# Mixing chosen sets in fp16 high and low parts, weight tiles in a ring of three, and new orders of work

## What was changed

The sets are scaled by a power of two (found from their largest magnitude in the head, taken out again through `prob`) and held as an fp16 high and an fp16 low part; the weight e is split alike. The mix is three fp16 products (high x high, high x low, low x high) in place of one fp32 product, and the choice is turned by four fp16 matmuls in place of one fp32 transpose. The weight tiles get rings of three buffers of their own (`ec_w`, `qb_w`, `hi_w`, `lo_w`), their steps are dealt anew to the engines, and the orders of loads, head and slot change on every engine.

```diff
-                for h in range(NH):
-                    rows = slice(h * N, (h + 1) * N)
-                    mm = pe.matmul(psM[:, h, :], mix[rows, r, :], sets[rows, t.place, :], start=True, stop=True)
+                for a, b in ((0, 0), (0, 1), (1, 0)):
+                    for h in range(NH):
+                        rows = slice(h * N, (h + 1) * N)
+                        mm = pe.matmul(psM[:, h, :], mix[rows, r, a, :], sets[rows, b, t.place, :],
+                                       start=(a + b == 0), stop=(a == 1))
...
-                pe.transpose(ps_mix, chosen[:, t.place % R2, :], ident[:]).then_inc(mix_turned, 1)
+                for a in range(2):
+                    for h in range(NH):
+                        mm = pe.matmul(ps_mix[h * N:(h + 1) * N, a * P:(a + 1) * P], chosen[:, t.place % R2, a, :],
+                                       ident16[:], start=True, stop=True)
...
+            def sets_maxima():
...
+                dve.tensor_reduce(sets_top[:, 0:1], sets_rows.rearrange("p b c -> p (b c)"), AX.X, ALU.max,
+                                  apply_absolute_value=True).then_inc(sets_max_done, 1)
...
+            def sets_low(g):
...
+                bs = slice(g * B // 2, (g + 1) * B // 2)
+                dve.scalar_tensor_tensor(out=sets[:, 1, bs, :], in0=sets_rows[:, bs, :], scalar=sets_top[:, 2:3],
+                                         in1=sets[:, 0, bs, :], op0=ALU.mult, op1=ALU.subtract).then_inc(sets_low_done, 1)
...
             def choice(t):
...
+                dve.tensor_tensor(e_parts[:, r, 1:2], e2[:, r:r + 1], e_parts[:, r, 0:1],
+                                  ALU.subtract).then_inc(e_low_done, 1)
...
+        W_ON = {
+            "up": ("act", "act", "act", "act", "act", "act", "act", "act"),
+            "magic": ("dve", "dve", "dve", "dve", "dve", "dve", "dve", "dve"),
+            "add": ("dve", "dve", "pool", "pool", "dve", "pool", "dve", "dve"),
+            "round": ("pool", "pool", "dve", "pool", "dve", "pool", "pool", "pool"),
+            "down": ("act", "pool", "act", "act", "act", "act", "act", "act"),
+            "high": ("act", "act", "act", "act", "act", "act", "act", "act"),
+            "low": ("dve", "pool", "dve", "dve", "pool", "dve", "dve", "dve"),
+        }
```

The end of TensorE's head, and its slot:

```diff
             mix_sets(first(2))
-            turn_choice(first(3))
-            mix_sets(first(3))
-            turn_scores(first(4))
             layer(first(0), 0, 0)
             layer(first(0), 0, 1)
+            turn_scores(first(4))
             layer(first(0), 0, 2)
+            turn_x(first(5))
             layer(first(0), 1, 0)
+            scores(first(5))
+            turn_choice(first(3))
             layer(first(0), 1, 1)
             layer(first(0), 1, 2)
+            turn_x(first(6))
+            mix_sets(first(3))
             layer(first(1), 0, 0)
...
             def slot(k, live):
-                if live(1):
-                    scores(k.plus(1))
+                if live(3):
+                    turn_x(k.plus(3))
                 if live(0):
                     mix_sets(k)
                 if live(-2):
                     layer(k.plus(-2), 0, 0)
-                if live(1):
-                    turn_scores(k.plus(1))
+                if live(2):
+                    scores(k.plus(2))
                 if live(-2):
                     layer(k.plus(-2), 0, 1)
+                    layer(k.plus(-2), 1, 0)
                     layer(k.plus(-2), 0, 2)
-                    layer(k.plus(-2), 1, 0)
                     layer(k.plus(-2), 1, 1)
-                if live(2):
-                    turn_x(k.plus(2))
                 if live(1):
                     turn_choice(k.plus(1))
+                if live(2):
+                    turn_scores(k.plus(2))
                 if live(-2):
                     layer(k.plus(-2), 1, 2)
```

More of the change, by code:

```diff
@@ L147, in flamingo_block @@
         top8 = sb("top8", [P, R2, 8], F32)
[L148 to L151, removed]
+        sets = sb("sets", [P, 2, B, HALF], F16)
+        e_parts = sb("e_parts", [P, R2, 2], F16)
+        chosen = sb("chosen", [P, R2, 2, N], F16)
+        mix = sb("mix", [P, R2, 2, P], F16)
         idx8 = sb("idx8", [P, R2, 8], U32)
@@ L217, in flamingo_block, with w_done @@
         wdown_done = sem("wdown_done")
-        w_v_done = sem("w_v_done")
-        w_e_done = sem("w_e_done")
[L221 to L228, removed]
+        W_ON = {
[7 more added lines that the diff above has]
+        }
+        w_sems = {(step, on): sem(f"w_{step}_{on}") for step in W_ON for on in sorted(set(W_ON[step]))}
+        def w_done(step, w):
+            on = W_ON[step][w]
+            return w_sems[step, on], W_ON[step][:w + 1].count(on)
+        w_e_done = sem("w_e_done")
+        w_ht_turned = [sem(f"w_ht_turned{r}") for r in range(R3)]
+        w_lt_turned = [sem(f"w_lt_turned{r}") for r in range(R3)]
         x_loaded = [sem(f"x_loaded{r}") for r in range(R4)]
@@ L243, in flamingo_block @@
         ld_sets = sem("ld_sets")
+        ident16_done = sem("ident16_done")
+        sets_max_done = sem("sets_max_done")
+        sets_max_turned = sem("sets_max_turned")
+        sets_power_done = sem("sets_power_done")
+        sets_power_ready = sem("sets_power_ready")
+        sets_up_done = sem("sets_up_done")
+        sets_high_done = sem("sets_high_done")
+        sets_low_done = sem("sets_low_done")
+        e_high_done = sem("e_high_done")
+        e_low_done = sem("e_low_done")
         top8_done = sem("top8_done")
@@ L338, in w_cols, with w_scale_up_on, w_add_magic_on, w_rounded_on @@
             return slice(w * KB, (w + 1) * KB)
[L340 to L348, removed]
+        def w_scale_up_on(eng, w):
+            eng.wait_ge(wup_done, group_of(w) + 1)
+            eng.tensor_tensor(blocks(w_rows[:, w, :]), blocks(w_rows[:, w, :]), wide(w_up[:, w_cols(w)]),
+                              ALU.mult).then_inc(w_done("up", w)[0], 1)
+        def w_add_magic_on(eng, w):
+            eng.wait_ge(*w_done("magic", w))
+            eng.tensor_tensor(w_rows[:, w, :], w_rows[:, w, :], ec_w[:, w % R3, :].bitcast(BF16),
+                              ALU.add).then_inc(w_done("add", w)[0], 1)
+        def w_rounded_on(eng, w):
+            eng.wait_ge(*w_done("add", w))
+            if w >= R3:
+                eng.wait_ge(*w_done("down", w - R3))
+            eng.tensor_tensor(qb_w[:, w % R3, :], w_rows[:, w, :], ec_w[:, w % R3, :].bitcast(BF16),
+                              ALU.subtract).then_inc(w_done("round", w)[0], 1)
+        def w_dequantise_on(eng, w):
+            eng.wait_ge(wdown_done, w // HB + 1)
+            eng.wait_ge(*w_done("round", w))
+            eng.tensor_tensor(blocks(w_rows[:, w, :]), blocks(qb_w[:, w % R3, :]), wide(w_down[:, w_cols(w)]),
+                              ALU.mult).then_inc(w_done("down", w)[0], 1)
+        def wait_for_high(eng, w):
+            eng.wait_ge(*w_done("down", w))
+            if w >= R3:
+                wait_w_turned(eng, w_ht_turned, w - R3)
+                eng.wait_ge(*w_done("low", w - R3))
+        def w_low_on(eng, w):
+            eng.wait_ge(*w_done("high", w))
+            if w >= R3:
+                wait_w_turned(eng, w_lt_turned, w - R3)
+            eng.tensor_tensor(lo_w[:, w % R3, :], w_rows[:, w, :], hi_w[:, w % R3, :],
+                              ALU.subtract).then_inc(w_done("low", w)[0], 1)
         def first(t):
@@ L374, in load_x, with load_wq, load_sets @@
                 sp.dma_start(xs[:, t.place, :], x[t.place, bass.ds(row_of(t), P), :]).then_inc(x_loaded[t.place], 16)
-            for w in range(HB):
-                load_w(w)
-            for c in range(WQ_CHUNKS):
+            def load_wq(c):
                 ks = slice(c * KB // WQ_CHUNKS, (c + 1) * KB // WQ_CHUNKS)
                 sp.dma_start(wq_rows[:, ks, :], w_q.rearrange("(k p) d -> p k d", p=P)[:, ks, :]).then_inc(ld_wq[c], 16)
-            for w in range(HB, OB):
-                load_w(w)
-            load_x(first(0))
-            for h in range(NH):
-                sp.dma_start(sets[h * N:(h + 1) * N],
+            def load_sets(h):
+                sp.dma_start(sets_rows[h * N:(h + 1) * N],
                              ctx_sets.rearrange("b n d -> n b d")[:, :, h * HALF:(h + 1) * HALF]).then_inc(ld_sets, 16)
-            load_x(first(1))
-            for m in range(2, R4):
-                load_x(first(m))
             def reload(t):
@@ L434, in store @@
                                  x1[:, t.place, :]).then_inc(out_stored[t.place], 16)
+            load_w(0)
+            load_w(1)
+            load_w(2)
+            load_w(3)
+            load_w(4)
+            load_x(first(0))
+            load_w(5)
+            load_w(6)
+            load_wq(0)
+            load_sets(0)
+            load_w(7)
+            load_wq(1)
+            load_x(first(1))
+            load_wq(2)
+            load_wq(3)
             turn_w_high(0)
+            turn_w_high(1)
+            load_x(first(2))
+            load_sets(1)
```

(231 more changed lines are left out.)

201 lines of the change are left out of this document (99 added, 102 removed).

## What the kernel has to compute

```python
# attention over sets
q = layernorm(x) @ W_q.T + b_q
scores = q @ desc_router.T / sqrt(1024)          # 64 sets, those not named masked
weights = softmax(top 2 of scores)               # two sets for each token
x = x + tanh(g_xattn) * (weights @ set_states)   # "the mix", fp32
# feed-forward
xd = per_token_dequant(layernorm(x))             # blocks of 128, rounded to fp8 e4m3 and back
wd = per_block_dequant(weight)                   # blocks of 128 x 128, the same
x = x + tanh(g_ffn) * (xd @ wd.T).astype(bfloat16)
```

## The kernel as it stood

| | before |
|---|---|
| time, median of 3 | 519.15 us |
| profiled execution | 518.73 us |
| its span in the profile | 516.9 us |
| TensorE (PE) busy | 468.9 us, 91% |
| VectorE (DVE) busy | 383.0 us, 74% |
| ScalarE (ACT) busy | 351.1 us, 68% |
| GpSimd (POOL) busy | 257.0 us, 50% |
| first feed-forward matmul starts | 89.95 us |
| granted PE clock, 50 to 75 us | 0.57 |

### Profiler output for the unedited kernel

How to read it: one execution, slowest core, us unless ns; L and a number is a source line. 1 busy time by engine, 2 the same in 40 slices (tenths; PEclk the granted TensorE clock), 3 DMA queues, 4 the chain that set the end, 5 groups by cost and what they waited for, 6 DMA issues and landing times.

```text
span 516.9 us, 8257 instructions
## 1 busy us (share of the span) xinstructions
PE 468.9 (91%) x2580; PEld 239.3 (46%) x2580; DVE 383.0 (74%) x930; ACT 351.1 (68%) x718; POOL 257.0 (50%) x196
## 2 busy tenths in 40 slices
PE   1774545999999999999999999999999999999996
PEld 1262332445554555445555555555555455544442
DVE  4998999667787777777777777777777877777621
ACT  2758886376777777777677776777677776777731
POOL 6796874444444444444444444444444444444430
PEclk9978656899999999999999999999999999999999
DMA  8991657367666666666777666677666666644664
GB/s 293 409 235 21 141 125 140 83 164 162 154 156 125 160 142 147 156 154 149 162 162 162 151 153 150 156 162 162 162 155 155 140 133 145 177 103 106 160 154 122
DMA packets 102247, 80.74 MB, mean 156 GB/s; under 512 B 87308, under 2 KB 87316, under 8 KB 102228
## 3 DMA queue, kind: packets, MB, share of 16 engines
q1 hardware_dynamic: 96624, 63.98, 48.7%
q0 software_dynamic: 4464, 16.25, 16.5%
q10 hardware_dynamic: 1140, 0.28, 0.3%
HBM read 26.50 MB, written 16.78 MB: 84 GB/s over the span
## 4 chain that ended last, share of the span: by engine, by line
PE 82%; DVE 6%; issue 4%; ACT 3%; DMA 2%; POOL 2%; DVEq 1%; SPq 0%; ACTq 0%; POOLq 0%
PE psF L961 61%; PE psG L916 6%; PE psM L945 6%; PE psX L905 5%; PE psF L892 2%; DMA r_rows<-in_L_xattn_desc_router 1%; ACT w_rows L621 1%; POOL xv L539 1%; DVE lo L1107 1%; DVEq L1133 1%; PE psS L856 1%; PE psS L926 1%; PE psM L934 1%; DMA wt<-hi 1%; ACT xt L651 1%
## 5 line engine op out<-in xcount | busy, mean ns | idle before, releaser
L961 PE MATMUL psF<-wt,late 128*128 128x512 f16 x1536 | 345.7, 381 | 0.0
L961 PEld LDWEIGHTS psF<-wt,late 128*128 128x128 f16 x1536 | 148.5, 98 | 186.8 <-issue 23.5
L539 POOL TENSOR_TENSOR xv<-xv,ec 128x1024 f32<-128x1024 f32 x32 | 68.1, 2128 | 175.2 <-DVE ec L1230 175.2
L1186 DVE SCALAR_TENSOR_TENSOR late<-psM,prob,xs 128x1024 f32<-128x1024 f32 x32 | 41.1, 1283 | 57.4 <-PE psM L945 53.1
L621 ACT ACTIVATE xv<-xv,up 128x128 f32<-128x128 f32 x256 | 78.3, 388 | 7.6 <-DVE up L1218 7.4
L545 POOL TENSOR_TENSOR xv<-qb,down 128x1024 f32<-128x1024 bf16 x32 | 61.9, 1934 | 3.5 <-DVE qb L1240 3.5
L700 ACT ACTIVATE hi<-xv 128x1024 f16<-128x1024 f32 x32 | 33.8, 1057 | 42.1 <-POOL xv L545 40.3
L552 POOL DMA_DIRECT2D late<-late x31 | 27.8, 897 | 55.3 <-ACT late L717 55.3
L706 ACT ACTIVATE ob<-psF,pow 128x512 bf16<-128x512 f32 x64 | 43.6, 681 | 17.0 <-PE psF L961 17.0
L679 ACT ACTIVATE xv<-late,negm 128x1024 f32<-128x1024 f32 x32 | 36.7, 1148 | 16.8 <-DVE negm L1191 16.3
L651 ACT ACTIVATE xt<-psX 128x1024 f32<-128x1024 f32 x32 | 32.7, 1023 | 19.6 <-PE psX L905 19.6
(11 more groups left out here) (94 smaller groups left out, 463.9 us busy)
## 6 DMA issues: line engine op xcount, KB each, us to landing
xs<-in_x SPq DMA_DIRECT2D x32, 512.0 KB, 4.5
late<-late POOLq DMA_DIRECT2D x31, 512.0 KB, 4.6
out_x<-late SPq DMA_DIRECT2D x31, 512.0 KB, 5.2
w_rows<-in_L_ffn_weight SPq DMA_DIRECT2D x8, 512.0 KB, 11.9
late<-in_L_xattn_W_q SPq DMA_DIRECT2D x4, 1024.0 KB, 13.1
sets<-in_ctx SPq DMA_DIRECT2D x2, 512.0 KB, 18.6
late<-hi SPq DMA_TRANSPOSE x32, 3.1
late<-lo SPq DMA_TRANSPOSE x32, 5.6
```

The costliest lines, as they stand in the source:

```text
L539: pool.tensor_tensor(xv[:, r, :], xv[:, r, :], ec[:, r, :].bitcast(BF16), ALU.add).then_inc(t_done, 1)
L961: mm = pe.matmul(psF[h][:], rows[:, r, k, :], wt[:, w, k, h * HALF:(h + 1) * HALF], start=(part == 0 and k == 0), stop=(part == 2 and k == ...
L1186: dve.scalar_tensor_tensor(out=x1[:, t.place, :].rearrange("p (h c) -> p h c", h=NH), in0=psM[:], scalar=prob[:, r:r + 1], in1=xs[:, t.pla ...
```

## Measured

Run time stayed within half a per cent, down by 0.36%.

| | before | after |
|---|---|---|
| median of 22 runs | 519.36 us | 517.41 us |
| ratio, 95% interval | | 0.9964, 0.9952 to 0.9976 |
| profiled span | 516.9 us | 514.9 us |
| first feed-forward matmul, tile 0 | 89.95 us | 85.16 us |
| first feed-forward matmul, tile 2 | 115.19 us | 113.24 us |

The account below looks back on a forecast made before the run. The prediction took TensorE to bound the slots; about 0.3 us saved in each of 28 made 8.4 us, and with a first layer perhaps 1 or 2 us earlier the time was put at 509.5 us, range 500 to 518.

Parts of the forecast that it names:

- TensorE sets the time in the slots: Slots, 200 to 300 us: TensorE busy all 100 us, VectorE 76; what leaves TensorE's slot leaves the time.
- the three fp16 pairs: Mix in TensorE's slot: three pairs of fp16 matmuls take about 0.65 us, perhaps 0.8 with gaps, for 1.06.
- the two halves do run side by side: Mix on TensorE: its halves, on separate rows, were taken to run at once, not serially.
- the sum for the slots: TensorE's slots: 0.25 to 0.4 us saved a tile, about 0.3 x 28 = 8.4 us in all.
- the turn of the choice cost up to 0.1 us: TensorE's slot: turning the choice by four small matmuls may give back up to 0.1 us.
- First layer 1 or 2 us earlier: Head: first layer expected within a few us of where it was, perhaps 1 or 2 us earlier.
- what VectorE would regain: Head: VectorE disturbed less by GpSimd, with 12 weight steps for 19; offsets some 10 us more work, no size given.
- The delay that was feared from a fuller VectorE: Head, rival: first layer starts some 12 us later, outweighing the slots' saving; about 522 us; slower given 0.16.
- The passes over the sets: Head: added VectorE work over the sets, put at 5 us.

## Looking back

### Why the prediction was right and wrong

The main cause of the small gain: in the slots the fp16 mix saved 0.30 us of TensorE's time a tile, and the new order and the new turn of the choice took 0.37 us back, mostly by three more steps between array forms at about 0.1 us each, so that a slot went from 13.64 to 13.71 us. The 2 us that the kernel gained came from the head.

- **That TensorE sets the time in the slots was right.** It was busy for all of 200 to 300 us before and after, and each edit tried that shortened or lengthened its slot moved the whole time the same way.
- **That the three fp16 pairs take 0.65 to 0.8 us in place of 1.06 was right**: 0.76. The six matmuls follow each other by 0.127 us on average, where feed-forward matmuls of the same 512 columns take 0.217 each, so the two halves do run side by side, as was assumed.
- **The step that failed is the sum for the slots: 0.3 us saved in each of 28, 8.4 us in all.** It took the other pieces of the slot as unchanged, and let only the turn of the choice cost up to 0.1 us. It priced each block of matmuls by itself and not the steps between blocks. When a matmul uses the array in another form than the one before it (128 x 128, 128 x 64 or 64 x 128 rows and columns), its weight load is not begun under the matmul before but starts with its own (both at 265.92 us for the scores, while for the turn of x, of the same form as the matmuls before it, the load starts at 262.15 and the matmul at 262.37), and about 0.1 us goes. Before, scores (128 x 64) and mix (64 x 128) stood side by side: three such steps. After, the turn of the choice became four matmuls of 64 columns, a form of its own, and scores and mix were set apart: six. How much of the longer turn of the choice is its step and how much its four matmuls is not split. The pieces, from start to start in us:

| piece of a slot | before | after |
|---|---|---|
| mix | 1.06 | 0.76 |
| turn of the choice | 0.10 | 0.23 |
| turned scores | 0.11 | 0.17 |
| turn of x | 0.87 | 0.96 |
| 32 feed-forward matmuls | 6.91 | 7.01 |
| scores | 1.03 | 1.02 |
| 8 + 8 feed-forward matmuls | 3.56 | 3.56 |
| sum | 13.64 | 13.71 |

- **What shows that it is the form.** With the choice turned at full width, the changed kernel's slot took 13.45 us and the kernel 511.8 us. With the scores moved beside the mix, 13.61 and 514.8. With both, 13.35 and 510.0 (single runs from 507.3 to 512.1); the slot is then shorter than before by 0.29, what the mix saves. In the kernel before, with its fp32 mix, a turn of x moved between scores and mix lengthened the slot to 13.79 us, 3.9 us over 26 slots (the kernel took 523.3 us for 518.1), although no step between fp16 and fp32 was added and TensorE did the same matmuls. In none of these kernels does TensorE wait for another engine from 120 to 500 us. So neither the types nor another engine held the slot.
- The Trainium skill, TensorEngine Tiling (Array Packing), section Key Properties, says that a change of the tiling mode, not merely of the tile, drains TensorE. The trace agrees: the weight loads that start with their matmuls stand at these steps, and by the runs a step costs about 0.1 us, up to 0.15. Three more steps a slot at that price cancel the mix's 0.30 us, and they could have been counted in the diff.
- **The head gained about what was forecast, in part by luck.** First layer 1 or 2 us earlier, was the forecast, with no price for what VectorE would regain; it started 4.8 us earlier (85.16 for 89.95 us), with work moved behind it, and the first feed-forward matmul of tile 2, a better mark, 1.95 us earlier (113.24 for 115.19). By that mark the changed kernel has also turned x of two more tiles and the scores of one more, 1.85 us by the pieces before (2 x 0.87 + 0.11). The last slots lack that work, which pays for the 0.07 us that each slot lost: from the mark to the first feed-forward matmul behind the last mix both kernels take 366.4 us.
- **The delay that was feared from a fuller VectorE did not come.** The passes over the sets cost 4.8 us of VectorE, as estimated at 5 (2.3 for the maximum, 2.5 for the low parts), yet it was busy for 61.5 of the first 75 us where it had been for 63.1, and ScalarE made the high part of tile 0 at 79.6 us for 83.7. With GpSimd busy for 40.9 us of that stretch instead of 58.3, VectorE's weight steps ran faster (low parts 1303 ns for 1536 on average). The traces show how: a low part of a weight that began while GpSimd worked on a 128 x 1024 tile (four of eight before, two of six after) took 1.30 to 2.45 us and ended 1.08 or 1.09 us after that operation; the others took 1.21 to 1.23.
- **What gained in the head is not split.** With the end of TensorE's head put back alone the changed kernel took 526.3 us; with only that order put into the kernel before, 528.4. In the one TensorE waited 3.1 us for ScalarE's copy of a turned choice, in the other ScalarE 10.1 us for TensorE's turn of it, and in both the granted clock stood at 0.50 for some 4 us behind a wait of TensorE. What the weight rings, the dealing of steps and the orders each gave of the 2 us is therefore not shown; moving ScalarE's order along was not tried. The granted clock differed too: it was 0.57 from 90 to 94 us before and 0.90 from 85.2 to 89 us after, at the start of the first layer.

### What to carry to other kernels

Where TensorE is full, count the steps between array forms in its order as well as the matmuls, and put blocks of one form, or two partial forms, next to each other. A block that shrinks in a new form can lose its gain in the neighbours: measure from start to start over a whole slot, and look for weight loads that start together with their matmul. When the order of one engine is changed at a pipeline's start, look at the orders of those that feed it: here TensorE's alone, moved either way, lost about 9 us.

### What the runs showed that was not expected

- A step between array forms costs 0.1 to 0.15 us at a granted clock of 1.00, seen in the neighbours: the last feed-forward block before the choice went from 6.91 to 7.01 us, and back to 6.92 with the choice at full width.
- A step from fp16 to fp32 at one form costs nothing that these rows show: with the choice turned in fp16 at full width, it and the fp32 turn of the scores behind it take 0.11 us each.
- A low part of a weight on VectorE that began under a GpSimd operation over a 128 x 1024 tile got little done beside it: in six of six cases it ended 1.08 or 1.09 us after that operation, where alone it takes 1.22 us in all.
- TensorE's granted clock was 0.50, its lower level of 1.2 GHz, at the start of a layer that followed a wait of 5.88 us (110.4 to 114 us, with the first layer moved ahead in the kernel before).
